# One branch over the wide path, one merged product in the edge sweep, and the second attention's strips finished from PSUM into the closing layers' buffer

### Which function is being tuned?

```python
def gat_conv(x, src, dst, W, att_src, att_dst, bias, heads, out_c, concat):
    xh = (x @ W).reshape(N, heads, out_c)
    a_src = jnp.sum(xh * att_src, axis=-1)
    a_dst = jnp.sum(xh * att_dst, axis=-1)
    alpha = jax.nn.leaky_relu(a_src[src] + a_dst[dst], 0.2)
    m = segment_max(alpha, dst)
    e = jnp.exp(alpha - m[dst])
    coef = e / segment_sum(e, dst)[dst]
    return segment_sum(xh[src] * coef[:, :, None], dst) + bias

x = layernorm(x + gin(x, src, dst, edge_weight))     # sum of weighted neighbours, two linear layers
x = layernorm(x + mean(x, edge_index))               # mean of neighbours, two linear layers
x = layernorm(x + gat_conv(elu(gat_conv(x, 8 heads)), 1 head))
x = layernorm(x + sage(x, edge_attr, src, dst))      # five layers: (C h + edge terms + h) / deg, W, relu
return x
```

### What was edited?

It has three parts.

**Merged products in the sweep.** The three products over 400 elements become one over 1200. The factors lie in one buffer in which the is_equal of slot s fills part s of plane 0 and the products fill plane 1 + s. ScalarE writes the weights for each slot in an order rotated by the slot, with three activations more per tile, and TensorE turns seven fields instead of five. The matmuls stay as many and as wide.

```diff
+    dve.tensor_tensor(hot[:, 0, :, s], k.keys..., key.broadcast_to(shape), ALU.is_equal).then_inc(hot0, 1)
...
-    for f, weight in enumerate(weights):
-        ins = dve.tensor_tensor(key_hot[:, :, 1 + f], key_hot[:, :, 0], weight.broadcast_to(shape), ALU.mult)
+    return dve.tensor_tensor(hot[:, 1 + s], hot[:, 0, :, s:s + 1].broadcast_to(whole),
+                             weights[:, of.start // PAIR:of.stop // PAIR].unsqueeze(3).broadcast_to(whole), ALU.mult)
...
+    pe.matmul(out[:, 0:2 * KEYS], low_hot, hot[:, 0:2 + s:1 + s, h, s, :, c], start=start, stop=False,
+              skip_group_check=True)
+    for part in range(1, PARTS):
+        ins = pe.matmul(out[:, KEYS:2 * KEYS], low_hot, hot[:, 1 + s, h, (s + part) % PARTS, :, c], start=False,
...
-                    nc.scalar.activation(tab[:, t % 2], pT[:, :, :], ACT.Copy).then_inc(tabs, 1)
+                    nc.scalar.activation(tab[:, t % 2], pT[:, 0:2, :], ACT.Copy).then_inc(tabs, 1)
+                    for s in range(HOTS):
...
+                        ins = nc.scalar.activation(weights[:, t % 2, s].rearrange("p h f c -> p f h c"), parts, ACT.Copy)
```

```diff
+    spread = nc.values_load(k.wide[0:1, 0:1], min_val=0, max_val=1)
+    with nc.If(spread > 0):
...
-        turn_counts(nc, k, f"turn_back{n}", wide_only=True)
-        store_rows(nc, k, g, [(0, g.src_rows)], f"srows{n}", True)
-        gat_max(nc, k, g)
-        turn_counts(nc, k, f"turn{n}", wide_only=True)
+        with wide_stages(nc, k):
+            turn_counts(nc, k, f"turn_back{n}")
+            store_rows(nc, k, g, [(0, g.src_rows)], f"srows{n}", None)
+            gat_max(nc, k, g)
+            turn_counts(nc, k, f"turn{n}")
...
-        store_rows(nc, k, g, [(2, g.dst_rows[0]), (3, g.dst_rows[1])], f"drows{n}", True)
-        gat_sums(nc, k, g, True)
+        with wide_stages(nc, k):
+            store_rows(nc, k, g, [(2, g.dst_rows[0]), (3, g.dst_rows[1])], f"drows{n}", None)
+            gat_sums(nc, k, g, None)
+            if n == 2:
+                gat_nodes(nc, a, k, g)
```

```diff
-                        ins = dve.tensor_copy(sums[:, j % 2, c:c1, :], acc[...])
+                        ins = dve.reciprocal(rw[:, c:c1], acc[...][:, :, D])
+                    link(ins)
+                    dve.wait_ge(residual, j + 1)
+                    for c in range(STRIP):
+                        ins = dve.scalar_tensor_tensor(
+                            out=k.agg[...], in0=acc_tile(j, c)[:, 0:D],
+                            scalar=rw[:, c:c + 1], in1=x[:, j % 2, c, :], op0=ALU.mult, op1=ALU.add)
                     ins.then_inc(acc_out, 1)
+                    dve.wait_ge(acc_out, j + 1)
+                    for c in range(STRIP):
+                        ins = dve.bn_stats(stats[:, c, :], k.agg[...])
+                    ins.then_inc(counted, 1)
+                    dve.wait_ge(counted, j + 1)
+                    for c in range(STRIP):
+                        ins = dve.bn_aggr(k.mv[:, j * STRIP + c, :], stats[:, c, :])
+                    link(ins)
...
+                dve.tensor_scalar(var[:, :], k.mv[:, :, 1], LN_EPS, None, ALU.add).then_inc(var_ready, 1)
+                dve.wait_ge(std, 1)
+                dve.reciprocal(k.mv[:, :, 1], var[:, :])
...
+            def _(pool):
+                pool.wait_ge(bias_in, 16)
+                for i in range(STRIPS):
+                    pool.wait_ge(x_in[i % 2], 16 * (i // 2 + 1))
+                    pool.tensor_tensor(x[:, i % 2], x[:, i % 2], mid(b[:, :], STRIP), ALU.add).then_inc(residual, 1)
...
+                def apply_norm(t):
+                    dve.tensor_scalar(tile_of(t), tile_of(t), k.mv[:, t, 0:1], k.mv[:, t, 1:2], ALU.subtract,
+                                      ALU.mult).then_inc(applied, 1)
...
+                        if l == 0 and s + AHEAD < TILES:
+                            apply_norm(s + AHEAD)
...
+                for i in range(STRIPS):
+                    sp.wait_ge(applied, (i + 1) * STRIP)
+                    sp.dma_start(strip_of(k.x3, i), strip_view(i)).then_inc(x_stored, 16)
...
-                    edge_terms(l)
+                        edge_terms(l)
...
+                        if l == 0 and s == STRIP:
+                            edge_terms(0)
...
                         dve.wait_ge(low, TILES)
+                        dve.wait_ge(x_stored, 16 * STRIPS)
                         dve.memset(agg[:, LIVE:NP], 0.0).then_inc(padded, 1)
```

More of the change, by code:

```diff
@@ L367, in window_sums, with merged_hots, merged_sums @@
     return ins
+def merged_hots(dve, k, low_hot, hot, s, tab, weights, of, hot0, seen):
+    n = of.stop - of.start
+    low = tab[:, 0, of].rearrange("p (h c) -> p h c", c=QW).unsqueeze(2)
+    key = tab[:, 1, of].rearrange("p (h c) -> p h c", c=PAIR).unsqueeze(2)
+    shape = [P, n // PAIR, KEYS, PAIR]
+    whole = [P, n // PAIR, PARTS, KEYS, PAIR]
+    dve.tensor_tensor(hot[:, 0, :, s], k.keys.rearrange("p t a c -> p (t a) c").unsqueeze(1).broadcast_to(shape),
+                      key.broadcast_to(shape), ALU.is_equal).then_inc(hot0, 1)
+    dve.tensor_tensor(low_hot[:, :, :, :], k.lows[:, :, :].unsqueeze(1).broadcast_to([P, n // QW, P, QW]),
+                      low.broadcast_to([P, n // QW, P, QW]), ALU.is_equal)
+    dve.wait_ge(hot0, seen)
+    return dve.tensor_tensor(hot[:, 1 + s], hot[:, 0, :, s:s + 1].broadcast_to(whole),
+                             weights[:, of.start // PAIR:of.stop // PAIR].unsqueeze(3).broadcast_to(whole), ALU.mult)
+def merged_sums(pe, out, low_hot, hot, s, h, c, start):
+    pe.matmul(out[:, 0:2 * KEYS], low_hot, hot[:, 0:2 + s:1 + s, h, s, :, c], start=start, stop=False,
+              skip_group_check=True)
+    for part in range(1, PARTS):
+        ins = pe.matmul(out[:, KEYS:2 * KEYS], low_hot, hot[:, 1 + s, h, (s + part) % PARTS, :, c], start=False,
+                        stop=part == PARTS - 1, skip_group_check=True)
+    return ins
 def sweep_counts(nc, a, k):
@@ L2295, in _ @@
                         load(i + 2)
-                    sp.wait_ge(normed, i + 1)
-                    sp.dma_start(strip_of(g.out, i), out_of(i)).then_inc(stored[i % 2], 16)
-                for s in (0, 1):
-                    sp.wait_ge(stored[s], 16 * len(range(s, STRIPS, 2)))
+                    if first:
+                        sp.wait_ge(normed, i + 1)
+                        sp.dma_start(strip_of(g.out, i), out[:, i % 2]).then_inc(stored[i % 2], 16)
+                if first:
+                    for s in (0, 1):
+                        sp.wait_ge(stored[s], 16 * len(range(s, STRIPS, 2)))
             @block.scalar
@@ L2312, in _ @@
                 links = 3 if first else 3 + NORM_LINKS
+                if not first:
+                    dve.memset(k.mv[:, :, 0], 0.0)
+                    dve.memset(k.mv[:, :, 1], 1.0)
                 dve.wait_ge(consts, 16)
@@ L2456, in edge_terms @@
                             pe.matmul(acc[:, bank, 0:hi - lo], of[:, l, :], edges[0:rows, lo:hi],
-                                      start=rows == ES, stop=False, skip_group_check=True)
+                                      start=l > 0 and rows == ES, stop=False, skip_group_check=True)
                 def aggregate(l, s):
@@ L2583, in low_part @@
                                           ALU.subtract).then_inc(low, 1)
+                for t in range(AHEAD):
+                    apply_norm(t)
                 raise_counts(0, 0, ON_DVE[0])
```

209 lines of the change are left out of this document (121 added, 88 removed).

### What did one profiled run look like?

The page is one execution under the profiler, slowest core; times in us unless marked ns, Lnnn a source line. Parts: engine busy times, 40 slices in busy tenths (PEclk is TensorE's granted clock), DMA queues, the critical chain, the costliest instruction groups (busy, mean ns, idle before and its releaser), DMA issues. The chain is left out here.

```text
span 2174.0 us, 57241 instructions
## 1 busy us (share of the span) xinstructions
PE 1647.7 (76%) x22964; PEld 1484.0 (68%) x22964; DVE 1521.7 (70%) x2713; ACT 1223.1 (56%) x1910; POOL 881.9 (41%) x554
## 2 busy tenths in 40 slices
PE   5599999964588872298887888812897099999996
PEld 1599999953466752187777778712897078988985
DVE  6799999934587763399999999953685734444445
ACT  1355555421355542299888889911675056666665
POOL 0799899602454450288888797100000000000000
PEclk9799999975799995599999999966899589999998
DMA  1100000002111113210111110022100300000001
GB/s 55 40 13 14 11 15 11 13 7 82 47 45 53 48 37 71 51 37 11 41 40 40 40 36 21 22 63 73 67 13 15 105 6 1 3 1 3 16 1 49
DMA packets 84081, 71.66 MB, mean 33 GB/s; under 512 B 21790, under 2 KB 74161, under 8 KB 83713
## 3 DMA queue, kind: packets, MB, share of 16 engines
q1 hardware_dynamic: 80487, 65.31, 10.3%
q0 software_dynamic: 3328, 2.56, 0.6%
HBM read 49.01 MB, written 18.84 MB: 31 GB/s over the span
## 5 line engine op out<-in xcount | busy, mean ns | idle before, releaser
L2172 ACT ACTIVATE branch_mask<-branch_row,att_att 128x3126 bf16<-128x3126 f32 (+1 forms) x208 | 460.8, 2289 | 49.1 <-DMA branch_row<-dst_row 38.0
L2472 PE MATMUL sage_acc<-sage_cr,sage_hl 128*128 128x448 f32 x1750 | 380.1, 372 | 0.0
L438 POOL DMA_INDIRECT swp_slab<-records,e_rows x100 | 321.6, 3216 | 90.8 <-POOLq L119 56.1
L2249 PE MATMUL branch_acc<-branch_v,branch_mask 128*128 128x102 bf16 (+1 forms) x5000 | 297.4, 214 | 63.2 <-DVE branch_mask L2199 40.5
L2472 PEld LDWEIGHTS sage_acc<-sage_cr,sage_hl 128*128 128x128 f32 x1750 | 324.2, 189 | 27.6 <-issue 0.4
L2428 POOL TENSOR_TENSOR sage_xr<-sage_xr,sage_b 128x640 f32<-128x640 f32 x5 | 7.8, 1575 | 787.9 <-DMA sage_xr<-x 787.9
L2205 DVE TENSOR_TENSOR branch_mask<-branch_mask,k_C 128x3126 bf16<-128x3126 bf16 (+1 forms) x208 | 312.5, 1549 | 20.5 <-ACT branch_mask L2172 19.8
L2498 ACT ACTIVATE sage_cr<-k_C 128x896 fp32r<-128x896 bf16 x250 | 235.2, 945 | 159.3 <-PE sage_acc L2472 154.8
L2249 PEld LDWEIGHTS branch_acc<-branch_v,branch_mask 128*128 128x128 bf16 (+1 forms) x5000 | 255.1, 100 | 88.7 <-DVE branch_mask L2199 44.8
L2556 DVE CAST sage_cr<-k_C 128x896 fp32r<-128x896 bf16 x250 | 127.6, 511 | 228.6 <-PE sage_acc L2472 225.2
L362 PE MATMUL swp_pw<-swp_key_hot,swp_low_hot 128*128 128x100 bf16 x1568 | 201.0, 218 | 29.1 <-DVE swp_key_hot L356 28.9
(11 more groups left out here) (297 smaller groups left out, 2894.8 us busy)
## 6 DMA issues: line engine op xcount, KB each, us to landing
branch_row<-dst_row SPq DMA_DIRECT2D x24, 384.0 KB
mean_feat<-in_edge_attr SPq DMA_DIRECT2D x50, 144.0 KB, 2.2
branch_row<-dst_row SPq DMA_DIRECT2D x8, 411.0 KB
table<-lin_tab SPq DMA_DIRECT2D x5, 340.0 KB, 5.5
branch_tab<-table SPq DMA_DIRECT2D x8, 212.5 KB
att_sums<-branch_mask SPq DMA_DIRECT2D x8, 212.5 KB, 2.4
post_sums<-att_sums SPq DMA_DIRECT2D x5, 340.0 KB, 3.3
table<-lin_tab SPq DMA_DIRECT2D x5, 322.5 KB, 2.5
```

What stands on the lines that cost most here:

```text
L438: pool.indirect_dma_start(slab[:, t % 2, j * ROW:(j + 1) * ROW, :].rearrange("p e f -> p (e f)"), None, k.records, bass.IndirectOffsetOnAx ...
L2172: nc.scalar.activation(mask[:, slot(e, s), cols(lo, hi)], row[:, cols(lo, hi)], ACT.Relu, bias=g.att[:, 1, bass.ds(h + s * heads, 1)], sca ...
L2249: ins = pe.matmul(block_of(e, t)[0:wide.stop - wide.start], mask[:, slot(e, s), wide], v[:, s, 0:2, :, :].rearrange("p x r c -> p (x r c)" ...
L2472: ins = pe.matmul(acc[:, bank, 0:hi - lo], hl[:, part, g % RING, :], cr[:, n % CR_SLOTS, lo - first:hi - first], start=False, stop=s == TI ...
```

### How long did it take before?

| What | us |
|---|---|
| median of 3 runs (lowest, highest) | 2176.25 (2167.15, 2178.49) |
| the profiled execution, device time | 2175.78 |
| its span, first to last instruction | 2174.0 |
| busy TensorE | 1647.7 (76% of the span) |
| busy VectorE | 1521.7 (70%) |
| busy ScalarE | 1223.1 (56%) |
| busy GpSimd | 881.9 (41%) |

### Faster or slower?

The kernel now needs 4.8% less time.

The changed kernel takes 2070.18 us (median of 4 runs, 2064.48 to 2072.14) against 2172.88 for the kernel before in the same runs: a ratio of 0.9518, with an interval from 0.95 to 0.9537. A second time, in other runs, it took 2071.96 (2066.42 to 2075.86, 5 runs; ratio 0.9517, interval 0.9496 to 0.9539). The forecast was 2068. The profiled execution took 2069.24, with a span of 2067.4 against 2174.0: 106.6 us less, where the sum said 108.

The account below looks back on a forecast made before the run. No engine has room in the sweep; a serial stretch precedes the closing layers. Gains of 27 (sweep), 18.4 and 5 (wide path) and 57.7 (second attention to closing layers) make 108: 2175.8 - 108 = 2068 us, range 2055 to 2098.

Parts of the forecast that it names:

- Merged product: Sweep: one product over 1200 elements takes 0.70 us instead of 0.83 for three; 27 us gained, bounds 0 and 32.
- VectorE waits a little in every batch: Sweep: with TensorE the bound by almost 1 us a tile, VectorE pauses six times a tile; 14.3 us a tile.
- gathers without 10 us pieces: Sweep, a sign that the forecast holds: GpSimd's gathers no longer have pieces of 10 us.
- VectorE idle before its first is_equal: Sweep, a sign that the forecast holds: VectorE's idle time lies ahead of its first is_equal.
- The first rival: Sweep: the gathers keep the period, so the sweep gains nothing; 2095 us, chance 0.24.
- Wide path: One branch over skipped blocks: 18.4 us gained ahead of both attentions' shares, 5 after the first attention's sums.
- VectorE's jump stays short: Wide path, ahead of the shares: VectorE would start its shares earlier, up to 1.2 us more from each.
- Loop of the second attention: Each strip's finish added in the loop: 0.25 us stall for each of four strips, 1 us, bounds 0 and 9.
- TensorE needs that step about when it comes: Second attention's loop: VectorE's delayed sixth step of the next strip comes about when TensorE needs it; 0.25 us a strip.
- To the closing layers: Second attention to the end of layer 0: node stage removed, layer ends at 1764.8 instead of 1822.5; 57.7 us gained.
- The kept 4 us for the low clock: Closing layers' first layer: TensorE rests some 12 us before, so 4 us of low-clock loss remain, bounds 0 and 6.
- The slow product: Sweep, second rival: the product over 1200 runs at half rate, 1.34 us a batch; 2195 us, chance 0.05.

Follow-up runs that it names:

- late copy: Changed kernel with VectorE making the next batch's factors before copying the contraction out of PSUM; 2062.1 us.
- second profile: The changed kernel run and profiled once more, same code; 2071.96 us, sweep 378.5 us.
- early waits: Three waits in VectorE's first two sweep tiles, added to the changed kernel with late copy and finish in pieces; 2056.08 us.
- finish in pieces: Changed kernel with each strip's finish cut into three pieces, after the fifth, tenth and fifteenth step of the next strip; 2063.7 us.
- three slabs and late copy: Changed kernel with a third slab for the first fifteen tiles and the late copy together; 2081.62 us.

### Why was the prediction right, and where not?

**Merged product: the price was right, the place of the idle time was not.** The product's 0.70 us and TensorE's 14.1 a tile came out as worked out (14.14 in the late copy). The step that failed is "VectorE waits a little in every batch". VectorE's queue has the copy from PSUM ahead of the next factors, and the copy waits for TensorE's last share. So all of VectorE's slack lies in one idle time ahead of the copy, after which VectorE is behind and TensorE loses some 0.3 us a tile waiting for it. The period is 14.46 instead of the 14.3 of the sum, 3.7 us over 23 tiles, and the six tiles with a late slab add some 2.8: nearly all of what 20.3 lacks to 27. In the second profile, without most of the late slabs, it was 23.3. The bounds held both. The sign "gathers without 10 us pieces" was wrong for this kernel and right, from tile 6 on, for the late copy. So was "VectorE idle before its first is_equal": here it idles ahead of its copy.

**The first rival fell, though its rows were real.** The gathers are held, as the earlier trace rows showed, and still are, while the sweep gained 20.3; and a slab more gave the kernel before nothing (0.9995). The held gather isn't a cost that stands by itself: in the changed kernel pieces of 10 us go on to the last tile, and from tile 10 on no key waits for a slab. Over all fourteen traces of the study, 245 pieces took more than 5 us. 203 of them end 0.77 to 0.79 us after the first moment in them at which VectorE stands idle (for more than 0.06 us). The early waits show that this is a cause and no coincidence: VectorE was made to idle, and the piece ended. The other 42 end as long after a VectorE instruction that the next one follows without an idle time: 24 ahead of the moved copy, 18 ahead of a batch's first is_equal. Many such places pass without letting a gather through, and what tells them apart was not found.

So, as far as these runs show, the price of a held gather follows from how soon VectorE pauses. Where TensorE is the bound, VectorE pauses in time; where VectorE is, the slab comes late, which puts VectorE further behind, and it has only some 1 us a tile (14.14 less eight times 1.58 and 0.4) to regain up to 2.8. That would explain why the same code runs in two courses, and the early waits, which took away the first late slab, fit it; it was not shown further.

The Trainium skill (SBUF — State Buffer, Who interferes with whom) speaks of an exclusive lock on a shared pair of ports, and gives the whole instruction as its length for VectorE's two-port modes. The runs show a longer hold: through 18 instructions of VectorE and more (268.07 to 277.33 is nearly six batches of three), and through a copy that reads PSUM. They don't show all of it. After a held piece two or three more pass in 0.9 to 1.3 us while the products run, and which of them is held next was not settled.

**Wide path.** 20.3 for 18.4, and 5.4 for 5. The single branch leaves 4.9 and 4.7, not 5.7: beside a jump of 3.5 it has some 1.3 of its own, less than the 1.85 of a skipped block. That VectorE's jump stays short, which would have given 1.2 more each, did not happen; its next instruction comes 3.8 us after its branch, beside TensorE's 3.5. The rule quoted from the Trainium skill (Runtime: NRT & Kernel Launch, Instruction fetch mechanics) agrees with that number.

**Loop of the second attention.** The term that was mis-sized most: 1 us expected, 5.8 measured, inside the bounds of 0 and 9. The chain on VectorE was sized well (3.1 expected; 0.24, 1.38, 1.06 and 0.45 in the rows from 1629.64 on). What failed is "TensorE needs that step about when it comes": of the 3.7 us without a step only some 2.3 are covered, and TensorE waits up to 1.4 at each change. The row of 1.14 us a step could not show how far the weights run ahead. The finish in pieces shows that it was the length of the stop and not VectorE's work.

**To the closing layers.** From the loop's end to the end of layer 0 the sum had 91.7 us (1673.1 to 1764.8), and it took 87.85: the first product came after 10.2 us instead of 11.9, and layer 0 took 77.6 instead of 79.8. The kept 4 us for the low clock were too many: the first six tiles took 19.60 us where six of 2.83 take 17.0, so it cost 2.6. The granted clock is 0.50, the lower level, from 1640 to 1644 and 1.00 from 1650 on. The tiles at the full clock took 2.84 each and not 2.87, which is the rest. This gain of 3.9 and the loop's loss of 4.8 nearly cancel, which is why 57.7 was met so well.

**The slow product** did not come: 0.70 us, far from the 1.24 at which it would have decided. Stores of the strips and the wait behind them cost nothing that a row shows; TensorE has no gap between 1640 and 1718.

### What carries over to other kernels?

When work is taken off the busier of two engines, look where its new idle time will lie: an instruction in its queue that waits for the other engine gathers all of it in one place, and moving that instruction behind the next batch took another 2 to 8 us off the sweep here, beside the 20 to 23 of the cut itself. Work that is folded into a tight loop is to be cut into pieces no longer than the lead of the engine that feeds the bound; here 3.2 us at once cost 5.8 us, and the same 3.2 in three pieces nothing. Try such an order only with the engines balanced as they will be: the same move added 14 us to the sweep of the kernel before.

### What was not expected of the hardware?

A gather by GpSimd that takes 0.9 us when VectorE rests was held for up to 19.6 us in the changed kernel, and 22.1 with three slabs and late copy, while VectorE worked without a pause. In most cases it ended 0.77 to 0.79 us after VectorE's first idle moment, even one of only 0.19 us; a short copy from PSUM between the products, made without a wait, was no such moment. Layers 1 to 4 took 324.2 us instead of 325.8 with unchanged code, their tiles 3.06 and 3.10 in turn where before they took 3.09. The second profile has the same 324.2. The cause of that was not looked for.
